# Seven half products for four tile products: twelve squares instead of six in a four-layer graph network

### Which function is being tuned?

```python
def _L0_gnn_ref(x, adj, W, b, gamma, beta):
    rowsum = adj.sum(axis=1)
    d_inv_sqrt = jax.lax.rsqrt(rowsum + 1e-6)
    adj_norm = adj * d_inv_sqrt[:, None] * d_inv_sqrt[None, :]
    out = adj_norm @ (x @ W + b)
    out = (out - out.mean(axis=0)) * jax.lax.rsqrt(out.var(axis=0) + 1e-5) * gamma + beta
    return jax.nn.relu(out)

def _L1_gnn_ref(x, adj, W, b):
    x1 = swish((adj @ x) @ W + b)
    return swish((adj @ x1) @ W + b)

def _L2_gnn_ref(z, dist, W, B, mu, sigma):
    h = z @ W + B
    mask = (dist < 0.5) & ~eye
    r = jnp.where(mask, dist, 1.0)
    S = jnp.where(mask, exp(-(1/r - 1/mu)**2 / (2 * sigma**2)), 0.0)
    return S @ h

def _L3_gnn_ref(x, adj, weight, bias):
    a_hat = adj + eye
    d = rsqrt(a_hat.sum(axis=1))          # 0 where the sum is not positive
    return (d[:, None] * a_hat * d[None, :]) @ (x @ weight) + bias

# x: 4096 x 128, adj: 4096 x 4096, f32; each layer adds to x
for layer in (L0, L1, L2, L3):
    x = x + layer(relu(layernorm(x)), adj, ...)
```

### What was edited?

Layer 3's last sweep gets two more squares, (2, 2) and (2, 3) in units of two tile rows and columns, and keeps one plain product between its squares; tile (5, 4) leaves the chain of layer 2's sweep for a square, and the product (3, 3) goes forward into layer 2's sweep. Layer 0's second sweep gets four squares over tile rows 0 to 3 and columns 4 to 7, with all twelve slots for its tiles and the degree rows held in the finished support's buffer. The functions for squares become methods of the planner and take a layer. ScalarE scales layer 3's dense results into one of four result slots, VectorE adds x, and a separate step stores; ScalarE also copies the first sums of a row of squares that has no partials. The four additions of the identity to a diagonal tile become one instruction over all four blocks. At the start x comes in by single panels, and the support bias of the first three panels is a one-row matmul in place of a VectorE addition. The core of the diff (`half_forms`, `form` and `visit` are as before with a layer):

```diff
 Y_SLOTS = 2
+RESULT_SLOTS = 4
...
-X_PAIR_BEHIND = {(0, 0): 1, (2, 4): 2, (4, 3): 3}
-FIRST_ROW = ("norm 0 norm 1", "scale 0 transpose 0", "scale 1 support 0", "transpose 1 support 1", "", "", "bias 0 bias 1", "")
+X_BEHIND = {(0, 0): (2,), (7, 0): (3,), (2, 2): (4,), (3, 4): (5,), (4, 3): (6, 7)}
+FIRST_ROW = ("norm 0 norm 1", "scale 0 transpose 0", "scale 1 support 0", "transpose 1 support 1", "", "", "", "")
...
+BIAS_ON_PE = 3
+IN_THE_LAST_SWEEP = ((NP - 1, NP - 2), (1, 0), (5, 4))
+SQUARES = {L0: ((0, 2), (0, 3), (1, 2), (1, 3)), L3: ((0, 0), (0, 1), (0, 2), (0, 3), (2, 2), (2, 3), (1, 2), (1, 3))}
+PLAIN = [(2, 2), (2, 3), (3, 3), (6, 6), (6, 7), (7, 6), (7, 7)]
+EARLY_PLAIN = {(5, 4): (3, 3)}
+PLAIN_AMONG_SQUARES = (0,)
...
-    l0 = [(i, j, True, False) for i in up for j in range(i + 1, NP) if not early_layer0(i, j)]
+    l0 = [(NP - 2, NP - 1, True, False)]
...
+    def squares_of(self, layer, banks):
+        squares = []
+        rows = []
+        for n, (i, j) in enumerate(SQUARES[layer]):
+            q = Step("square", layer=layer, i=i, j=j)
+            q.first = i not in rows
+            if q.first:
+                rows.append(i)
+                self.count["squares"] += 1
+            q.order = self.count["squares"] - 1
+            q.last = SQUARES[layer][n + 1:n + 2] == () or SQUARES[layer][n + 1][0] != i
+            q.forms, q.banks = {}, banks
+            squares.append(q)
+        return squares
...
+    def pair(self, part, first, last, parts, forms, q):
+        bank = q.banks[part - 1]
+        s = self.emit("pair", layer=q.layer, i=q.i, j=q.j, k=self.count["product"], bank=bank, first=first, last=last,
+                      bank_free=self.bank_user.get(bank, ("main", 0)))
+        s.part, s.parts, s.forms = part, parts, forms
+        s.tiles = [x.tiles[tile] for _, tile, x, _ in parts]
+        s.halves = max(self.halves[q.layer, x.j] for _, _, x, _ in parts) + 1
+        s.operands = [self.made_by[q.layer, 2 * x.j + h] for _, _, x, _ in parts for h in (0, 1)]
+        s.square = q
+        self.count["product"] += 1
+        self.tick += 1
+        if last:
+            self.bank_user[bank] = (f"square {part}", q.order + 1)
+            self.bank_used[bank] = s.k + 1
+        return s.k
+    def combine(self, q, part):
+        i = q.i
+        s = self.emit("combine", layer=q.layer, i=i, k=q.k.get(part))
+        s.part, s.order, s.banks = part, q.order, q.banks
+        s.partials = [self.made.get(("partial", q.layer, 2 * i + h), 0) for h in (0, 1)]
+        s.added = max(self.added.get((q.layer, 2 * i + h), 0) for h in (0, 1))
+        s.y = [2 * i, 2 * i + 1]
+        if part in (3, 5):
+            h = part // 4
+            self.count["combined"] += 1
+            if q.layer == L3:
+                p = self.begin(L3, 2 * i + h, self.tick + (1 if q is self.last_square and part == 5 else 2), ready=("combined", self.count["combined"]), ev=None)
+                p.y = 2 * i + h
+            else:
+                self.emit("layer0_finish", i=2 * i + h, n=self.count["combined"])
+    def square_first(self, q, ahead):
+        self.half_forms(q.layer, q.j)
+        rows, columns = (2 * q.i, 2 * q.i + 1), (2 * q.j, 2 * q.j + 1)
+        q.tiles = {"a": self.visit(rows[0], columns[0])}
+        q.tiles["d"] = self.visit(rows[1], columns[1])
+        q.tiles["c"] = self.visit(rows[0], columns[1])
+        q.tiles["b"] = self.visit(rows[1], columns[0])
+        q.ones = 0
+        q.k = {1: self.pair(1, q.first, q.last, [("top", "d", q, "-a2-b2"), ("bottom", "a", q, "b1-b2")], 0, q)}
+        self.form(q, "a", "c")
+        self.form(q, "c", "d")
+        if ahead:
+            self.half_forms(q.layer, ahead.j)
+        if q.last:
+            self.combine(q, 1)
+        self.run_due()
+    def square_second(self, q):
+        q.k[2] = self.pair(2, q.first, q.last, [("top", "c", q, "a2-a1"), ("bottom", "b", q, "a1+b1")], q.forms["c"], q)
+        self.form(q, "b", "d")
+        if q.last:
+            self.combine(q, 2)
+        self.run_due()
+    def square_third(self, q, following):
+        q.k[3] = self.pair(3, q.first, q.last, [("top", "d", q, "a1+b2"), ("bottom", "a", q, "b2")], q.forms["d"], q)
+        if following:
+            self.form(following, "d", "a")
+        if q.last:
+            self.combine(q, 3)
+        self.run_due()
+    def square_fourth(self, other, q):
+        q.k[4] = self.pair(4, other.first, q.last, [("top", "b", other, "a1"), ("bottom", "b", q, "a1")],
+                           max(other.forms["b"], q.forms["b"]), q)
+        if q.last:
+            self.combine(q, 4)
+        self.run_due()
+        return q.last
...
+    def second_sweep(self):
+        every = [("main", b) for b in range(MAIN_BANKS)] + [("chain", b) for b in range(CHAIN_BANKS)]
+        row6, row7 = [self.groups["chain", L0, i].bank for i in (NP - 2, NP - 1)]
+        soon = [b for b in every if b not in (row6, row7, ROW_SUMS_BANK)]
+        squares = self.squares_of(L0, [soon[0], soon[1], ROW_SUMS_BANK, row7])
+        self.layer0_plain(0, 3, True, True)
+        self.layer0_plain(1, 3, True, True)
+        self.small("degree_rows")
+        self.product(self.last_row, L0, NP - 1, NP - 1, "chain")
+        self.half_forms(L0, 2)
+        self.half_forms(L0, 3)
+        for i in PARTED[:-1]:
+            self.emit("spill_add", i=i, chain_count=self.made["partial", L0, i])
+        self.square_first(squares[0], None)
+        self.form(squares[0], "d", "a")
+        plain = iter([(4, 5, True, False), (4, 6, False, False), (4, 7, False, True)])
+        open_sum = None
+        for n, q in enumerate(squares):
+            following = squares[n + 1] if n + 1 < len(squares) else None
+            if following:
+                self.square_first(following, None)
+            if open_sum is not None:
+                self.combine(open_sum, 5)
+                open_sum = None
+            if n % 2 == 0 and n and self.square_fourth(squares[n - 2], squares[n - 1]):
+                open_sum = squares[n - 1]
+            for turn in plain:
+                self.layer0_plain(*turn)
+                break
+            self.square_second(q)
+            self.square_third(q, following)
+            if n == 0:
+                self.emit("layer3_degrees")
+            if n == 1:
+                self.emit("layer3_degrees_end")
+        self.emit("layer0_evacuate", i=NP - 1, chain_count=self.row7_count)
+        self.layer0_plain(5, 6, True, False)
+        self.square_fourth(squares[-2], q)
+        self.combine(q, 5)
+        self.layer0_plain(5, 7, False, True)
+        self.product(self.visit(6, 7), L0, 6, 7, "chain")
...
+        squares = self.squares_of(L3, [mains[1], ("chain", 0), ("chain", 1), mains[2]])
+        self.plain_bank = {2: mains[2], 3: mains[2], 4: mains[0], 5: mains[0], 6: mains[0], 7: mains[1]}
...
+        turn = iter([t for t in PLAIN if t not in EARLY_PLAIN.values()])
+        self.last_square = squares[-1]
+        self.half_forms(L3, 0)
         plain(*next(turn))
-        half_forms(1)
+        self.half_forms(L3, 1)
         plain(*next(turn))
-        plain(*next(turn))
-        first(0)
-        third_form(0)
+        self.square_first(squares[0], squares[2])
+        self.form(squares[0], "d", "a")
         open_sum = None
-        for n in range(len(squares)):
-            if n + 1 < len(squares):
-                first(n + 1)
+        for n, q in enumerate(squares):
+            following = squares[n + 1] if n + 1 < len(squares) else None
+            if following:
+                self.square_first(following, squares[n + 3] if n + 3 < len(squares) else None)
             if open_sum is not None:
-                combine(open_sum, 5)
+                self.combine(open_sum, 5)
                 open_sum = None
-            if n % 2 == 0 and n and fourth(n - 1):
+            if n % 2 == 0 and n and self.square_fourth(squares[n - 2], squares[n - 1]):
                 open_sum = squares[n - 1]
-            plain(*next(turn))
-            second(n)
-            third(n)
-        plain(*next(turn))
-        fourth(n)
-        plain(*next(turn))
-        combine(squares[n], 5)
+            if n in PLAIN_AMONG_SQUARES:
+                plain(*next(turn))
+            self.square_second(q)
+            self.square_third(q, following)
+            if n == 0:
+                self.steps.append(self.row2)
+                self.emit("result_bias", i=NP - 1).bias3 = self.made["bias3"]
+        self.square_fourth(squares[-2], q)
+        self.combine(q, 5)
         for i, j in turn:
             plain(i, j)
...
-            wide = v < self.first_visits or v >= self.last_visits
-            slots = range(TILE_SLOTS + (S_SLOTS if wide else v < self.layer0_visits))
+            wide = v < self.layer0_visits or v >= self.last_visits
+            slots = range(TILE_SLOTS + (S_SLOTS if wide else 0))
...
+                if main == L2 and (i, j) in EARLY_PLAIN:
```

(157 more changed lines are left out.)

183 lines of the change are left out of this document (95 added, 88 removed).

### Where does the old version spend its time?

One profiled execution on the slowest core, in us unless ns is written; L12 is line 12 of the kernel. 1 busy time (PEld: TensorE's weight loads), 2 busy tenths in 40 slices (PEclk: granted clock), 3 DMA queues, 4 the chain that ended last, 5 costly groups with the idle time before them and its releaser, 6 DMA issues.

```text
span 1219.8 us, 9270 instructions
## 1 busy us (share of the span) xinstructions
PE 1169.7 (96%) x3221; PEld 537.8 (44%) x3221; DVE 820.9 (67%) x893; ACT 630.4 (52%) x488; POOL 104.4 (9%) x77
## 2 busy tenths in 40 slices
PE   1879999998999999999999999999999999999998
PEld 1444544444444444444445444444444444443334
DVE  6899981225766767677536677777476766769674
ACT  2222210003968988978736789878338496810000
POOL 2133300011400000000001000000111000000000
PEclk9989999999999999999999999999999999999999
DMA  9999987974697796869778455555765765686871
GB/s 362 420 420 422 420 355 268 376 270 181 231 377 293 283 392 252 321 233 345 297 285 345 170 175 186 183 190 196 291 242 204 267 239 205 230 287 242 334 269 52
DMA packets 52291, 338.73 MB, mean 278 GB/s; under 512 B 5749, under 2 KB 10774, under 8 KB 12054
## 3 DMA queue, kind: packets, MB, share of 16 engines
q1 hardware_dynamic: 42336, 303.06, 65.8%
q10 hardware_dynamic: 9910, 35.08, 7.3%
HBM read 305.60 MB, written 32.52 MB: 277 GB/s over the span
## 4 chain that ended last, share of the span: by engine, by line
PE 90%; DVE 4%; DMA 2%; ACT 1%; issue 1%; POOL 0%; SPq 0%; DVEq 0%; ACTq 0%
PE main L1623 49%; PE chain L1623 31%; PE chain L1642 3%; PE main L1642 3%; PE small L1658 2%; DMA tiles<-in_adj_dram 2%; DVE recips L1309 1%; PE small L1685 1%; DMA weights<-in_adj_dram 1%; PE main L1693 1%; ACT operand_a L1159 0%; PE small L1677 0%; DVE weights L1554 0%; PE small L1671 0%; ACT recips L1208 0%
## 5 line engine op out<-in xcount | busy, mean ns | idle before, releaser
L1623 PE MATMUL chain<-tiles,operand_b 128*128 128x512 f32 x632 | 288.1, 603 | 2.0 <-ACT operand_b L1116 2.0
L1623 PE MATMUL main<-tiles,operand_b 128*128 128x512 f32 x584 | 260.8, 596 | 0.3 <-ACT operand_b L1116 0.2
L1623 PE MATMUL main<-tiles,operand_a 128*128 128x512 f32 x512 | 225.4, 592 | 0.7 <-ACT operand_a L1152 0.7
L1562 DVE SCALAR_TENSOR_TENSOR weights<-tiles,weights 128x2048 f32<-128x2048 f32 x64 | 148.2, 2315 | 70.5 <-ACT weights L1218 70.3
L1623 PEld LDWEIGHTS chain<-tiles,operand_b 128*128 128x128 f32 x632 | 121.7, 194 | 153.5 <-issue 151.8
L1554 DVE TENSOR_TENSOR weights<-tiles,recips 128x2048 f32<-128x2048 f32 x64 | 148.0, 2312 | 57.6 <-ACT recips L1209 32.7
L1217 ACT ACTIVATE recips<-recips,radial 128x2048 f32<-128x2048 f32 x64 | 128.0, 2000 | 109.6 <-DVE recips L1556 102.5
L1623 PEld LDWEIGHTS main<-tiles,operand_b 128*128 128x128 f32 x584 | 109.5, 191 | 132.7 <-issue 131.4
L1556 DVE SCALAR_TENSOR_TENSOR recips<-weights,recips 128x2048 f32<-128x2048 f32 x64 | 146.7, 2292 | 2.2
L1623 PEld LDWEIGHTS main<-tiles,operand_a 128*128 128x128 f32 x512 | 96.2, 190 | 117.4 <-issue 116.6
L1208 ACT ACTIVATE recips<-tiles,tiny 128x2048 f32<-128x2048 f32 x64 | 127.6, 1993 | 7.4 <-DVE weights L1562 6.1
(11 more groups left out here) (173 smaller groups left out, 897.0 us busy)
## 6 DMA issues: line engine op xcount, KB each, us to landing
tiles<-in_adj_dram SPq DMA_DIRECT2D x230, 1024.0 KB, 6.8
kept_weights<-weights ACTq DMA_DIRECT2D x29, 1024.0 KB, 8.9
weights<-kept_weights SPq DMA_DIRECT2D x29, 1024.0 KB, 4.9
weights<-in_adj_dram SPq DMA_DIRECT2D x25, 1024.0 KB, 9.5
x<-in_x_dram SPq DMA_DIRECT2D x4, 512.0 KB, 14.7
tiles<-in_adj_dram SPq DMA_DIRECT2D x4, 512.0 KB, 19.6
weights<-degrees ACTq DMA_DIRECT2D x1, 2048.0 KB, 10.6
out_dram<-scratch ACTq DMA_DIRECT2D x7, 256.0 KB, 2.3
```

The costliest lines, as they stand in the source:

```text
L1562: nc.vector.scalar_tensor_tensor(out=t, in0=tile_of(s.visit), scalar=CUTOFF, in1=t, op0=ALU.is_lt, op1=ALU.mult).then_inc(weights_masked, 1)
L1623: last = nc.tensor.matmul(bank[:, :], operand_of[s.layer][:, B * s.j + b, :], moving[:, b, :], start=s.first and b == 0, stop=s.last and b ...
```

### How long did it take before?

| | |
|---|---|
| time, median of 3 runs | 1219.64 us |
| the profiled execution's own time, and its span | 1221.48 us, 1219.8 us |
| TensorE busy | 1169.7 us (96%), 3221 matmuls |
| VectorE busy | 820.9 us (67%) |
| ScalarE busy | 630.4 us (52%) |
| DMA | 338.73 MB, mean 278 GB/s |
| longest waits of TensorE | 16.7 us at the row-sum fold, 14.9 us at the first transposes |

### What happened to the run time?

The edit saved 0.71% of the run time.

The changed kernel takes 1211.46 us (median of six runs, 1210.08 to 1213.05) against 1220.55 us of the kernel before in the same comparison (1218.41 to 1221.23). The ratio is 0.9929, with a 95% interval of 0.9917 to 0.9940: faster by 9.1 us by the medians. The forecast was 1212.5 us in a range of 1207 to 1218.

A forecast was written before the change was run, and what follows sets the result against it. TensorE was taken as the bound where the change acts. 10.3 us saved, less about 1.8 us for pairs and changes, gave net 8.5 us; 1.5 us came off for waits, forecasting 1212.5 us, range 1207 to 1218 us.

The forecast's parts named there:

- TensorE as the bound: Layer 0's second and layer 3's last sweep: TensorE busy the whole window at clock 1.00, VectorE with room.
- Three products, 10.3 us: Squares go from six to twelve: layer 0 saves 2 products, layer 3 saves 1, 3 x 3.43 = 10.3 us.
- 1.8 us for 21 more pairs at up to 0.08 us and a few changes: Cost against the saving: about 21 more pairs at up to 0.08 us, a few changes between kinds at 0.2.
- 1.5 us for waits around combined sums: Layer 3's last sweep: VectorE's work nearly even with about 63 us of TensorE, so 1.5 us taken off.
- The start counted as nothing: Kernel start: twelve 128-column bias products fall into TensorE's idle time; the new order of x counts as nothing.
- The net: On the path: 8.5 us after pairs and changes, with 1.5 us then taken off for waits around combined sums.
- The other side: Last sweep: VectorE falls behind, 1.2 us a square over twelve, 2 us at batch normalisation, about 1227 us; slower: chance 0.07.

### Why was the prediction right, and which terms were mis-sized?

- **The cause.** The kernel became 9.1 us faster (ratio 0.9929, 0.9917 to 0.9940) because work worth three plain products of 3.43 us was taken off TensorE where it had no gap: two in layer 0's second sweep, one in layer 3. A square does 2 x 2 tiles with seven half products in place of four products; two half products side by side are a pair. With both sweeps put back and the rest of the change left in, the kernel took 1219.98 us, the time of the kernel before (ratio 0.9997, 0.9987 to 1.0006). With only layer 0's squares put back to plain products it took 1216.27 us, with only layer 3's two more squares put back 1214.63.
- **TensorE as the bound** was right. In the changed kernel it is busy for the whole of each stretch checked in the two sweeps at a granted clock of 1.00, and in layer 0 the chain from the first pair to the last product, 70.43 us in place of 75.55, has no gap.
- **Three products, 10.3 us,** was right as the gross saving; 3 x 3.43 us.
- **1.8 us for 21 more pairs at up to 0.08 us and a few changes** was mis-sized. The 0.08 us a pair came from two pairs in 7.02 us, in which the 0.15 us of one change were spread over both; a pair behind a pair costs 3.43 us, the same as a product. And 21 x 0.08 are 1.7 us already, which left 0.1 us for the changes. Each change between the kinds costs 0.15 us at the first pair and 0.20 us at the first product. In layer 0 the chain goes from products to pairs and back five times, 5 x 0.35 = 1.75 us, which is 6.87 - 5.12. In layer 3, where the plain products among the squares went from seven to one, it goes there and back five times in place of nine (the dense products count with the plain ones), which gives back 1.4 us: the same number of products and pairs, 32, from the first pair to the end of the last product, take 117.86 us in place of 118.50, although one dense product more (1.1 us) lies in that stretch. On balance the term was about 0.35 us and not 1.8. The Trainium skill's page "TensorEngine Tiling (Array Packing)", under Key Properties, says that changing the tiling mode drains TensorE; the 0.15 and 0.20 us at each change agree with that, and the page gives no figure.
- **1.5 us for waits around combined sums** was mis-sized. That VectorE's work in the last sweep is nearly even with TensorE's was right: VectorE is busy for 55.55 us of 60 there. But TensorE never waits for a tile sum there. With the scaling of the dense results given back to VectorE, 1.2 us more work for it in that window, TensorE waited 0.24 us for one and the kernel took 1209.85 us. A wait that had not been foreseen came instead: 0.9 us at the first plain product of layer 3's last sweep, for the bank that layer 2's last row had just left, 1.1 us with the slower product behind it. It is not in the traces with layer 3's squares put back.
- **The start counted as nothing** was right. With x in pairs of panels and the bias on VectorE again the kernel took 1211.86 us, though TensorE's waits at the row-sum fold grew from 4.3 to 17.7 us: the sweep behind it begins at 200.92 us instead of 201.15. TensorE worked longer ahead of it with the new start, and the DMA engines' share was 0.91 to 1.02 either way.
- **The net.** 10.3 - 1.8 - 1.5 = 7.0 us was forecast from 1219.64; 9.1 us were measured by the medians, 7.3 to 10.1 by the interval, and 8.7 us is the two sweeps' share of the traces. With the terms as measured the sum is 10.3 - 0.35 - 1.1 = 8.85 us. So most of the difference is the price of pairs and changes, which was put 1.45 us too high; the waits were put 0.4 us too high and at the wrong place.
- **The other side,** 1227 us by VectorE falling behind and squares waiting for tiles, did not happen. In layer 0's stretch from 225 to 270 us of the changed kernel (us, then busy us of TensorE, its weight loads, VectorE, ScalarE and GpSimd; granted clock, DMA share, GB/s) the loads kept up and TensorE did not wait:

```profile
225.00:270.00 45.00, 45.00 (x186) 15.37 (x183) 41.61 (x39) 2.41 (x4) 5.43 (x1) 1.00 0.87 324
```

### What carries over to other kernels?

Where TensorE has no gap, four tile products for seven half products save half a product for each square, as long as VectorE's tile sums fit beside; with VectorE busy for 55.55 of 60 us they still did, and at 56.75 TensorE began to wait for them. Put pairs together and plain products together: it is the change between them that costs, 0.35 us there and back, and not the pairs. And a wait that becomes shorter is worth what the next full stretch starts earlier by: 13 us less at the row-sum fold, a step of the first sweep, did not make the second sweep start earlier.

### What did the runs show of the hardware that was not expected?

Two half products of a pair go side by side. The timeline of TensorE in the changed kernel shows the two of one block (start, us, instruction):

```profile
1086.97 0.59 PE L1803 MATMUL main<-tiles,operand_a 128*64 128x512 f32 x1
1086.98 0.59 PE L1803 MATMUL main<-tiles,rows_t 128*64 128x512 f32 x1
1087.40 0.59 PE L1803 MATMUL main<-tiles,operand_a 128*64 128x512 f32 x1
1087.41 0.59 PE L1803 MATMUL main<-tiles,rows_t 128*64 128x512 f32 x1
```

They start 0.01 us apart and the next two 0.43 us later, the pitch of one full 128-column matmul instruction (3.43 / 8).

One product, the first behind a change of layers in which TensorE stood waiting for VectorE, took 5.40 us in the kernel before and in the two runs with one sweep undone, and 3.70 us in the changed kernel and in the three runs with the start, the scaling or both sweeps undone. The chain and a window of the kernel before, and then of the run with both sweeps undone:

```profile
693.50 5.40 PE chain L1623 x8
693.00:699.00 6.00, 5.50 (x9) 2.41 (x10) 2.74 (x2) 5.97 (x4) 0.00 (x0) 0.72 0.49 175
```

```profile
693.68 3.70 PE chain L1753 x8
693.00:699.00 6.00, 5.32 (x13) 2.46 (x14) 3.15 (x3) 5.97 (x4) 0.00 (x0) 1.00 0.45 175
```

The granted clock of this window (the third number from its end) is 0.72 in the first and 1.00 in the second; in the first it is 0.50, the lower of the two levels (1.2 GHz), from 695.2 to 698 us, and 1.00 (2.4 GHz) up to 694.36 us. TensorE had waited 1.95 us for VectorE right before the product in both, and the products around it are the same, so this is not the change's doing; why the clock fell in one of them stays open. It makes up 1.7 us of the 11.4 by which the two traces differ, where the medians differ by 9.1: of two traces' difference, what a granted clock explains has to be taken off first. The gain itself is not the clock's: over a whole execution its mean was 0.989 to 0.992 in the six of the changed kernel and 0.984 to 0.993 in those of the kernel before that were run beside the experiments, where the ones at 0.984 and 0.985 took 1218.81 to 1219.78 us and were not the slower ones.
